# Prologue of an attention and expert kernel: order of the turned tokens, latent rows by DMA, work moved between engines

### Which function is being tuned?

```python
xn = layernorm(x)                                   # x: 2 x 1024 x 256
# attention, 16 heads, D = 128 + 64, latents of rank 192 (queries) and 64 (keys, values)
q_latent, kv_latent = xn @ wq_down, xn @ wkv_down
q = concat(q_latent @ wq_nope, rope(q_latent @ wq_rope))
k = concat(kv_latent @ wk_nope, rope(kv_latent @ wk_rope))
v = kv_latent @ wv_up
attn = softmax(causal(q @ k.T / D ** 0.5)) @ v @ wo
# experts: E = 32, I = 96, top 8 of the router's logits, softmax over the chosen
h = silu(xn @ w_gate) * (xn @ w_up) * routing
out = x + attn + h @ w_down
```

### Which lines change?

The own tokens' tiles (8, 9) are normalised and turned before tiles 4 to 7; POOL normalises five of the ten tiles and writes the mask rows. The root takes EPS as a bias and reads `mv`, and the steps after it are three instead of five. 24 transposes of the identity run on PE before the first tokens. The first fold of `raw_a` and its high parts stand ahead of `root(1)` on ACT. The latents are taken once per half on ACT and their other places are filled by DMA, `khi[1]` and `kf[1]` too, in the place of DVE copies. The values' latents are transposes of `kf`. The router's choice and weights come earlier on DVE, and two `weigh` and two `down` stand before the first scores.

```diff
+BY_DVE, BY_POOL = [[0, 1], [8, 4, 5]], [[2, 3], [9, 6, 7]]
...
+            sp.wait_ge(kv_full, 2)
+            sp.wait_ge(kf_copied, 32)
+            for e in range(2):
+                sp.dma_start(kf[1][HALF[1 - e], e, :], kf[0][HALF[1 - e], e, :]).then_inc(kv_copied, 16)
+            sp.wait_ge(khi_copied, 64)
+            for e in range(2):
+                sp.dma_start(khi[1][HALF[1 - e], e, :].bitcast(F32), khi[0][HALF[1 - e], e, :].bitcast(F32)).then_inc(kv_copied, 16)
             sp.wait_ge(w_rows, 1)
             sp.dma_start(d["wT"], wrows[:, :]).then_inc(wrows_stored, 16)
...
+            def keep_busy(count):
+
+                for _ in range(count):
+                    nc.tensor.transpose(ps_y[:, 0:P], ident[:, :], ident[:, :])
...
             def value_latent():
 
+                pe.wait_ge(kv_full, 2)
+                pe.wait_ge(x_kept, 1)
                 for t in range(KT):
-                    for k in range(2):
-                        mm = nc.tensor.matmul(ps_v[:, t * KVR:(t + 1) * KVR], xT[:, k, t * P:(t + 1) * P], wl[:, k, WKV_AT:WKV_AT + KVR], start=k == 0, stop=k == 1)
+                    mm = nc.tensor.transpose(ps_v[:, t * KVR:(t + 1) * KVR], kf[0][HALF[1], 0, t * P:(t + 1) * P], ident[HALF[1], HALF[1]])
...
             pe.wait_ge(ident_loaded, 16)
-            turn(0, [side(0, "FA")[0], side(0, "KR0")[0]])
+            keep_busy(24)
+            turn(0, ps_s)
+            fold_a(0)
             pe.wait_ge(wl_loaded, 16)
             key_latent(0, ps_gu)
+            turn(2, [ps_v[:, k * QN:(k + 1) * QN] for k in range(2)])
             turn(1, ps_s)
-            turn(2, [ps_v[:, k * QN:(k + 1) * QN] for k in range(2)])
-            key_latent(1, ps_y)
             routing_logits()
-            fold_a(0)
+            own_products()
+            key_latent(1, ps_s[0])
+            gate_up(0)
             keys(0)
-            own_products()
-            gate_up(0)
             queries_rope(0)
             queries_latent(0)
+            turn_routing()
             value_latent()
-            for u in range(2):
+            gate_up(1)
+            for u in range(3):
                 maxima(0, u)
-            turn_routing()
-            maxima(0, 2)
-            gate_up(1)
+            down(0)
+            gate_up(2)
             for u in range(3, NMAX):
                 maxima(0, u)
-            gate_up(2)
+            down(1)
             fold_a(1)
             turn_maxima(0)
-            early = BEFORE[:]
+            early = BEFORE[2:]
...
             def root(g):
                 first, count = NORM[g]
-                act.wait_ge(norm_step, 6 * g + 1)
-                nc.scalar.activation(std[:, first:first + count], var[:, first:first + count], ACT.Sqrt).then_inc(std_done, 1)
+                act.wait_ge(aggregated, first + count)
+                act.wait_ge(eps_set, 1)
+                nc.scalar.activation(std[:, first:first + count], mv[:, first:first + count, 1], ACT.Sqrt, bias=eps[:, 0:1]).then_inc(std_done, 1)
...
-                nc.scalar.activation(kvst[HALF[0], cols], ps[HALF[0], :], ACT.Copy, scale=SCALE).then_inc(kvst_hi, 1)
+                nc.scalar.activation(kvst[:, cols], ps[:, :], ACT.Copy, scale=SCALE).then_inc(kvst_hi, 1)
+
+            def latent_full(g, ps):
+
+                cols = slice(g * CH, (g + 1) * CH)
+                act.wait_ge(kvst_lo, g + 1)
+                nc.scalar.activation(kf[0][HALF[1], 0, cols], ps[HALF[1], :], ACT.Copy, scale=SCALE).then_inc(kv_full, 1)
+
+            def spread_latent(g):
+
+                cols = slice(g * CH, (g + 1) * CH)
+                act.wait_ge(kvst_hi, g + 1)
                 for e in range(2):
-                    nc.scalar.activation(khi[0][HALF[1 - e], e, cols], ps[HALF[1 - e], :], ACT.Copy, scale=SCALE).then_inc(kv_hi, 1)
+                    act.dma_start(khi[0][HALF[1 - e], e, cols].bitcast(F32), kvst[HALF[0], cols].bitcast(F32)).then_inc(khi_copied, 16)
+                act.wait_ge(kv_full, g + 1)
+                act.dma_start(kf[0][HALF[0], 1, cols], kf[0][HALF[1], 0, cols]).then_inc(kf_copied, 16)
...
             act.dma_start(ident[:, :], d["ident"]).then_inc(ident_loaded, 16)
             root(0)
-            take_xT(0, [side(0, "FA")[0], side(0, "KR0")[0]])
+            take_xT(0, ps_s)
+            rope_weights_hi(0)
+            take_fold_a(0)
             root(1)
             act.wait_ge(std_done, 2)
             nc.scalar.activation(table_early[:, :], std[:, 0:1], ACT.Exp)
-            rope_weights_hi(0)
             latent_hi(0, ps_gu)
...
                 for e in range(2):
-                    inst = nc.vector.tensor_scalar(kf[0][HALF[1 - e], e, cols], ps[HALF[1 - e], :], SCALE, None, ALU.mult)
-                inst.then_inc(kv_full, 1)
...
             normalise(0)
             normalise(1)
             latent_low(0, ps_gu)
-            mask_rows()
-            latent_low(1, ps_y)
+            keep_own()
+            route_choice()
+            query_latent_low()
+            latent_low(1, ps_s[0])
             fold_low(0)
             keys_in(0, 0)
+            route_weights()
             first_rotation()
-            query_latent_low()
+            gate(0)
             keys_in(0, 1)
-            route_choice()
             queries_in(0)
             queries_sum(0)
             queries_latent_full(0)
-            route_weights()
-            gate(0)
+            gate(1)
+            weigh(0)
             for u in range(3):
                 maximum(0, u)
-            gate(1)
+            weigh(1)
+            gate(2)
             for u in range(3, NMAX):
                 maximum(0, u)
             join_maxima(0)
-            gate(2)
             fold_low(1)
-            for t in BEFORE:
-                weigh(t)
+            weigh(2)
...
-                if p == 0:
-                    second_latent_rows()
...
+            def normalise_rest(g):
+
+                pool.wait_ge(norm_step, NROOT * (g + 1))
+                for t in BY_POOL[g]:
+                    nc.gpsimd.tensor_scalar(xs[:, t, :], xs[:, t, :], mv[:, t, 0:1], rinv[:, t:t + 1], ALU.subtract, ALU.mult).then_inc(pool_normed, 1)
```

More of the change, by code:

```diff
@@ L53 @@
 TURN = [(0, 4), (4, 4), (KT, QT)]
+BY_DVE, BY_POOL = [[0, 1], [8, 4, 5]], [[2, 3], [9, 6, 7]]
+NROOT = 4
 WIDE = [2 * (QN - STEP * kt) for kt in range(KT)]
@@ L97, in build @@
         wl = sb("wl", [P, 2, WL])
-        stats, mv, var, std = sb("stats", [P, NTILES, 6]), sb("mv", [P, NTILES, 2]), sb("var", [P, NTILES]), sb("std", [P, NTILES])
+        stats, mv, std, eps = sb("stats", [P, NTILES, 6]), sb("mv", [P, NTILES, 2]), sb("std", [P, NTILES]), sb("eps", [P, 1])
         table_early = sb("table_early", [P, 1])
@@ L146, in build @@
         stats_done, aggregated, norm_step, std_done, normed = sem("stats_done"), sem("aggregated"), sem("norm_step"), sem("std_done"), sem("normed")
+        eps_set, pool_normed, khi_copied, kf_copied = sem("eps_set"), sem("pool_normed"), sem("khi_copied"), sem("kf_copied")
+        mask_set = sem("mask_set")
         transposed, xT_ready, latent_ready = sem("transposed"), sem("xT_ready"), sem("latent_ready")
@@ L214, in _ @@
             sp.wait_ge(x_kept, 1)
-            sp.wait_ge(latent_ready, 4)
+            sp.wait_ge(latent_ready, 3)
             sp.dma_start(xq[:, :, :], own).then_inc(xq_loaded, 16)
@@ L249, in turn @@
                 for j in range(count):
-                    pe.wait_ge(normed, first + j + 1)
+                    t = first + j
+                    if t in sum(BY_DVE, []):
+                        pe.wait_ge(normed, sum(BY_DVE, []).index(t) + 1)
+                    else:
+                        pe.wait_ge(pool_normed, sum(BY_POOL, []).index(t) + 1)
                     for k in range(2):
                         nc.tensor.transpose(banks[k][:, j * P:(j + 1) * P], xs[:, first + j, k * P:(k + 1) * P], ident[:, :]).then_inc(transposed, 1)
+            def keep_busy(count):
+                for _ in range(count):
+                    nc.tensor.transpose(ps_y[:, 0:P], ident[:, :], ident[:, :])
             def own_products():
-                pe.wait_ge(xT_ready, 5)
+                pe.wait_ge(xT_ready, 3)
                 for part in range(2):
                     for k in range(2):
-                        mm = nc.tensor.matmul(ps_s[0][:, part * QN:(part + 1) * QN], wl[:, k, WQ_AT + part * P:WQ_AT + (part + 1) * P], xqT[:, k, :], start=k == 0, stop=k == 1)
+                        mm = nc.tensor.matmul(ps_y[:, part * QN:(part + 1) * QN], wl[:, k, WQ_AT + part * P:WQ_AT + (part + 1) * P], xqT[:, k, :], start=k == 0, stop=k == 1)
                 mm.then_inc(latent_ready, 1)
             def routing_logits():
-                pe.wait_ge(xT_ready, 5)
+                pe.wait_ge(xT_ready, 3)
                 for t in range(QT):
                     for k in range(2):
-                        mm = nc.tensor.matmul(ps_s[1][:, t * E:(t + 1) * E], xqT[:, k, t * P:(t + 1) * P], wl[:, k, WG_AT:WG_AT + E], start=k == 0, stop=k == 1)
```

(105 more changed lines are left out.)

### What does the profiler show before the change?

How to read it: one execution, slowest core, us unless ns; L and a number is a source line. 1 busy time by engine, 2 the same in 40 slices (tenths; PEclk the granted TensorE clock), 3 DMA queues, 4 the chain that set the end, 5 groups by cost and what they waited for, 6 DMA issues and landing times.

```text
span 240.5 us, 3465 instructions; the slowest of 8 cores (238.5 to 240.5 us)
## 1 busy us (share of the span) xinstructions
PE 218.7 (91%) x1150; PEld 176.4 (73%) x1150; DVE 173.0 (72%) x429; ACT 101.9 (42%) x239; POOL 69.9 (29%) x59
## 2 busy tenths in 40 slices
PE   0399679999999999999999999999999899989993
PEld 0256576788688958896789678976896589568972
DVE  1987996878986757993799378937896679665234
ACT  2167332637415371538153806282526252806310
POOL 4010060166103901291119201931084109400000
PEclk9999995999999999999999999999999999999999
DMA  5999900757202372235322582055208300000001
GB/s 157 268 323 319 250 34 24 186 129 256 68 3 64 90 188 90 68 85 160 121 68 34 123 211 72 12 165 188 65 3 234 82 3 1 0 0 3 1 0 44
DMA packets 12274, 25.20 MB, mean 105 GB/s; under 512 B 1472, under 2 KB 6880, under 8 KB 12256
## 3 DMA queue, kind: packets, MB, share of 16 engines
q1 hardware_dynamic: 12112, 24.91, 36.3%
q10 hardware_dynamic: 144, 0.07, 0.2%
HBM read 24.67 MB, written 0.29 MB: 104 GB/s over the span
## 4 chain that ended last, share of the span: by engine, by line
PE 74%; DVE 13%; ACT 5%; issue 4%; DMA 2%; SPq 0%; DVEq 0%
PE ps_gu L431 16%; PE ps_s L365 12%; PE ps_v L379 11%; PE ps_y L441 7%; PE ps_m L337 5%; PE ps_s L370 3%; PE ps_y L418 3%; PE ps_m L411 3%; DVE qf L755 2%; PE ps_m L291 2%; DMA routing<-in_xk 2%; PE ps_gu L273 2%; DVE ksin L717 2%; DVE kcos L718 2%; PE ps_m L346 1%
## 5 line engine op out<-in xcount | busy, mean ns | idle before, releaser
L431 PE MATMUL ps_gu<-xown,raw 128*128 128x256 f32 x192 | 47.4, 391 | 0.6 <-DVE hf L808 0.5
L365 PE MATMUL ps_s<-qf,kf 128*128 128x256 f32 (+7 forms) x256 | 42.8, 305 | 0.0
L431 PEld LDWEIGHTS ps_gu<-xown,raw 128*128 128x128 f32 x192 | 37.2, 196 | 6.8 <-issue 1.6
L940 POOL TENSOR_TENSOR kf<-kcos,ksin 64x512 f32<-64x512 f32 x30 | 39.6, 1320 | 3.3
L771 DVE CUSTOM_DVE_ANT_0 ps_m<-ps_m,dmask 128x512 f32<-128x512 f32 x48 | 32.5, 711 | 10.6 <-PE ps_m L337 10.0
L936 POOL TENSOR_TENSOR ksin<-ksin,sink 128x512 f32<-128x512 f32 x15 | 19.6, 1307 | 66.7 <-DVE ksin L717 66.1
L365 PEld LDWEIGHTS ps_s<-qf,kf 128*128 128x128 f32 x256 | 37.3, 191 | 1.3
L379 PE MATMUL ps_v<-prob,vst 128*128 128x128 f32 (+7 forms) x120 | 35.1, 407 | 0.0
L337 PE MATMUL ps_m<-khi,qhi 128*128 128x512 f32 x48 | 25.8, 573 | 4.3 <-ACT bfold L563 2.3
L594 ACT ACTIVATE prob<-ps_s 128x512 f32<-128x512 f32 (+2 forms) x40 | 21.7, 550 | 13.8 <-PE ps_s L370 13.6
L928 POOL TENSOR_TENSOR rope_lo<-raw_a,rope_hi 128x384 fp32r<-128x384 f32 x8 | 8.0, 999 | 66.5 <-ACT rope_hi L553 66.5
(11 more groups left out here) (130 smaller groups left out, 306.6 us busy)
## 6 DMA issues: line engine op xcount, KB each, us to landing
raw<-in_e SPq DMA_DIRECT2D x24, 384.0 KB, 4.7
raw_a<-in_a SPq DMA_DIRECT2D x8, 512.0 KB, 7.3
raw_b<-in_b SPq DMA_DIRECT2D x8, 480.0 KB, 6.6
routing<-wT_scratch SPq DMA_DIRECT2D x4, 192.0 KB, 4.3
routing<-wT_scratch SPq DMA_DIRECT2D x12, 64.0 KB, 4.3
routing<-wT_scratch SPq DMA_DIRECT2D x8, 96.0 KB, 4.1
routing<-in_xk SPq DMA_DIRECT2D x2, 256.0 KB, 4.2
routing<-in_xk SPq DMA_DIRECT2D x1, 512.0 KB, 7.5
```

What stands on the lines that cost most here:

```text
L365: nc.tensor.matmul(ps_s[U % 2][:, at:at + w], kf[b][:, e, keys_of], qf[b][:, e, own], start=at == 0, stop=False, skip_group_check=True)
L431: mm = nc.tensor.matmul(ps_gu[:, at:at + QN], raw[s][:, w], xown[:, k, :], start=k == 0, stop=k == 1, skip_group_check=True)
L940: nc.gpsimd.tensor_tensor(kf[n % 2][HALF[e], e, cols], kcos[HALF[e], cols], ksin[HALF[e], cols], ALU.add).then_inc(k_sum, 1)
```

### How long did it take before?

| | |
|---|---|
| median of the runs | 242.21 us |
| the profiled execution's own time | 242.28 us |
| its span, slowest core | 240.5 us |
| busy over the span | PE 91%, DVE 72%, ACT 42%, POOL 29% |
| first transposes of tokens start | 9.19 us |
| first `scores` matmul starts | 46.47 us |
| PE busy from 60 to 120 us | 59.95 us |
| PE busy from 120 to 240 us | 114.00 us |
| granted PE clock from 35 to 38 and from 38 to 42 us | 0.59, 0.50 |
| `raw_a` issued, and from issue to landing | 3.3 us, 10.6 us |

### Did it help?

The kernel now needs 6.8% more time.

The changed kernel takes 258.2 us (257.9 to 260.3) against 242.1 us: a ratio of 1.068, 95% interval 1.061 to 1.075. It is 16 us slower.

The account below looks back on a forecast made before the run. DVE was taken to set the pace before the first score, and PE to be full from 60 us on. Maxima ending 1.5 us earlier plus 1.8 us of down products made 3.3 us: about 239.0 us, range 235.5 to 242.0.

Parts of the forecast that it names:

- the routing rows' way: On DVE ahead of the first maxima: weigh(0) waits for rows back near 39 to 40 us, eating about 2 us.
- DVE's relief: On DVE before the first score: some 6 us of work leaves, and 2.5 to 3 us remain as gain.
- The two early down products: First pass on PE: two of three early down products leave it, saving two thirds of 2.75 us, 1.8 us.
- The slow-clock stretch: PE around the first maxima: low-clock time should shrink, helping them end about 1.5 us earlier; no size of its own.
- Its way to the slower side: Before the maxima: root(1) waits longer for raw_a and fold, routing returns after 43 us, PE idles at low clock; 243.5 us.

Follow-up runs that it names:

- both edits: The changed kernel with the four latent copies behind the routing spreads on SyncE, and early weigh and down back behind the first maxima: 248.0 and 249.4 us.

### Why was the prediction wrong?

The prediction was 239.0 us, 3 us faster; the measured time is 258.2 us, 16 us slower and outside its range.

**The main cause** is the place of the first `weigh` on DVE. It needs the routing weights, which go to HBM and back, and it was put ahead of the first maxima, which need nothing of them. DVE works through its list in order, so the maxima, the turned maxima and the first scores all waited for that round trip: DVE stood idle for 12.4 us, PE for 11.7 us. In the kernel before, nothing but moving `weigh(0)` and `weigh(1)` ahead made it 9.0 us slower (251.4 us against 242.5); in the changed kernel, nothing but moving the early `weigh` and `down` back made it 9.7 us faster (248.5 us, the mean of two runs, against 258.2).

**The step that failed: the routing rows' way.** The prediction saw this wait and priced it at 2 us: rows leaving at 30 to 31 us, back at 39 to 40, DVE ready near 37. They left at 31.75 us, and came back at 53.1. It took the old round trip of at most 8.8 us, whose store had been issued with nothing else under way, and put the latent copies ahead of it in SyncE's queue at nothing. In the new kernel SyncE first waits for a latent copy issued at 28.61 us that takes 8.45 us, then issues four copies in 3 us, so that the store starts 8.4 us after its rows are ready; it lands in 4.65 us instead of 1.5, and the spreading back takes another 8.3 us. With the four copies moved behind the routing transfers, the store started at once but took 5 to 9 us on most cores amid the bulk loads, and the time was 254.5 us, measured once. So the list's order is a smaller part, worth nothing once `weigh` stands behind the maxima (248.0 and 249.4 us with both edits, 248.2 and 248.8 with `weigh` and `down` moved back alone). Small copies issued from ACT's queue beside the loads of SyncE's took 7.1 to 10.4 us. The Trainium skill, page "DMA: Bandwidth & Descriptors", section "Queues, rings and completion order", says that each DMA engine takes turns between its queue rows packet by packet. Which packets went first here no trace shows.

**DVE's relief was right in direction and gained nothing.** The prediction took some 6 us of work off DVE, gave 2.5 to 3 us back to a later `root(1)`, and kept 2.5 to 3 us as gain. The work did leave DVE: it normalises three tiles in 1.22 us instead of six in 2.73, and the latents' copies (twice 1.39 us) and the mask rows (1.45 us) are gone. But DVE reached the first `weigh` at 40.7 us, where the kernel before was at its first maximum at 37.9. `root(1)` ran at 16.1 us (12.8 before), 3.4 us later. And the engine whose list was relieved now idled for logits and latents between 18 and 28 us: it took up the first key product at 28.4 us, against 24.7 before. Relief of a busy engine is worth something only where its inputs are already there.

**The two early down products gained nothing.** The prediction took two thirds of 2.75 us, 1.8 us, out of the first pass. In the changed kernel PE waits 1.80 us in that pass for DVE ahead of the second `gate_up`, and 1.80 to 1.84 us on all eight cores: the products had filled that wait. On six of the eight cores, the slowest among them, the `gate_up` behind it also ran 2.86 to 3.65 us instead of 1.97. From one turning of the maxima to the next, the first pass took 26.55 us on the slowest core against 24.89 before; on the two cores without the slow `gate_up` it took 24.88 and 24.92, so even there nothing was saved. That PE looked full in this pass before was the work of those products.

**The slow-clock stretch grew instead of shrinking.** The prediction counted on a shorter one without giving it a price. From 38 to 42 us the kernel before had a granted clock of 0.50; the changed one had 0.53 on average from 42 to 59 us, and 0.50 from 42 us to the end of PE's idling, after 0.87 from 38 to 42 us. The Trainium skill, page "TensorE: Matmul & The Clock Gate", section "HAM oscillation — how this bites in real kernels", describes this: a wait for data lets the clock fall, and the next work starts cold. The trace agrees: behind the 11.7 us of idling a `gate_up` took 3.19 us and not 1.97.

**Its way to the slower side had the right parts and the wrong size.** It named `root(1)` behind `raw_a` and routing back after 43 us, and made 243.5 us of it. Late `root(1)` is real: with `weigh`, `down` and the copies put back, moving `root(1)` ahead of the work on `raw_a` brought it from 14.8 to 17.9 us back to 11.8 to 12.8, and the time from 248.0 and 249.4 us down to 246.2. The typical core gained nothing by it (median first scores 48.4 us without, 48.6 with); in the profiled executions, a core on which `raw_a` came at 15.6 us set the time without it, and with it no core had so late a load, so how the edit saves its 2 to 3 us is not shown.

**What stays open.** Of the 16 us, about 12 are gone once `weigh`, `down`, the four copies and `root(1)` are put back; at 246.2 us the kernel is still 1.5% above the one before. Its traces show where the rest lies, by the medians of the eight cores: the first maximum on DVE starts 1.5 us later (39.4 us against 37.9), from there to the first scores it takes 1.5 us more (9.4 against 7.9), and the first pass 0.9 us more (25.8 against 24.9). Between 44 and 48 us PE was busy for 2.0 to 2.6 of the 4 us at a granted clock of 0.73 to 0.93, where in the kernel before it was busy throughout at 1.00 on every core; and the `gate_up` between the two groups of maxima took 3.0 to 3.6 us, against 2.0 to 3.75 (medians 3.5 and 2.4). The change also moved the `gate_up` products among the first maxima in PE's list. Putting the first fold of `raw_a` back behind the logits gave 247.6 us: the median of the first scores fell to 46.9 us, but two cores ran near 20 us at half clock and were later. So neither the fold nor the latents by DMA, POOL's share of the tiles, the warm-up transposes or the place of the `gate_up` products is shown to be the rest; the last four were not tried alone.

### What carries over to other kernels?

Before moving an operation up in an in-order engine's list, ask what it waits for at its new place and what stands behind it: an operation that needs a round trip through HBM belongs behind all work that does not. A transfer's time in a quiet stretch is no price for the same transfer among bulk loads, and what stands ahead of it in the issuing engine's list, waits included, is part of its latency. Work that fills a wait is not saved by moving it away: look at what would run in its place.

### What did the runs show of the hardware?

A store of 32 KB landed in 1.5 us when nothing else was under way, and in 3.3 to 9.8 us when it was issued into bulk loads or behind copies. On the slowest core of the changed kernel, copies of 128 KB from one part of the on-chip memory to another took 7.1 to 10.4 us beside the loads, where copies of 256 KB took 3.5 to 5.0 us some 9 us later, when the loads had landed. The same matmuls (`gate_up`, 8 records) took 1.97 us at the full granted clock and 3.75 us at 0.50. In one execution two of eight cores had a granted clock of 0.50 and 0.54 from 19 to 25 us where the six others had 1.00, and their first scores started at 50.5 and 51.3 us, against 45.1 to 48.1 us; the slowest core is the time.
